# Causal attention rebuilt on 64-row products, chunks of one head group and half the queries, and three shared bank pairs

## The edit

- The q and k stacks hold two heads on the two halves of the partitions: head pairs (even, odd) at rows 0 to 63 and 64 to 127, 61 rows for the a pass and 64 for the b pass. Each product of 125 or 128 rows becomes one of 61 or 64 rows, the two heads of a pair one after the other into two neighbouring banks.
- Masks are products of a shifted identity with a table, in two pieces of 64 rows for each head. Their tables are built by GpSimd during the first expert FFN (31 selections of at most 320 columns; not shown).
- A chunk is one group and half of the queries: 16 chunks a stage; in the second batch the later half comes first. The maxima make one round trip a chunk, issued by SyncE.
- Projections, transposes, a pass, b pass and output tiles all take turns on three pairs of banks (0 to 5); the mixed values alternate between banks 6 and 7. One reduction covers the two heads of a pair. The order of the work comes from a small plan that follows VectorE and ScalarE.
- In the front, TensorE subtracts each bf16 part from the projection in the bank by a product with minus the identity, and ScalarE keeps all three parts; each part is stored once for each product row block that holds it. Six stacks are held, filled by halves.
- The turned tile of attention values is kept by ScalarE, not VectorE.

```diff
-ROW_MAX = P - 3
+HALF = P // 2
+ROW_MAX = HALF - 3
 GH = 4
...
-O_BANKS, A_BANKS = (4,), (5, 6, 7)
-RING = 3
+SLOTS, O_BANKS = 3, (6, 7)
+RING = 6
+N_TABLES = 31
 
 
...
+        order = [1, 2, 0, 3] if windowed else list(range(NG))
+        chunks = [(NG * b + k, b, order[k], c) for b in range(B) for c in ((0, 1) if b == 0 else (1, 0)) for k in range(NG)]
...
+        front = [("xt", 0), ("proj", 0), ("xt", 1), ("sub", 0, 0), ("sub", 0, 1), ("proj", 1), ("v", 0), ("sub", 1, 0), ("xt", 2),
+                 ("sub", 1, 1), ("v", 1), ("proj", 2), ("xt", 3), ("sub", 2, 0), ("proj", 3), ("sub", 2, 1), ("v", 2),
+                 ("sub", 3, 0), ("v", 3), ("sub", 3, 1)]
+        schedule = [(ev[0], ev) for ev in front]
+        TURN_NS, PV_LAG, LATE_NS = 7500, 3, 1500
+        units = [u for k in range(len(chunks)) for u in max_units(k)]
+        steps = [st for k in range(len(chunks)) for st in exp_steps(k)]
...
+        bank_of = lambda slot: 2 * (slot % SLOTS)
...
+            def store(hx):
+                b, half = divmod(hx, 2)
+                for r in range(3):
+                    for w, which in ((0, Q_PARTS), (1, K_PARTS)):
+                        sp.wait_ge(part[r], 2 * hx + w + 1)
+                        for c in range(NPROD):
+                            if which[c] == r:
+                                sp.dma_start(scratch[b, w, :, HD * c:HD * c + HD, cols(half)],
+                                             parts[b][:, 2 * half + w, r, :]).then_inc(stored[hx], 16)
...
+                for w, dst in ((0, qs), (1, ks)):
...
+                        sp.dma_start(dst[rows_of(odd, NPROD * HD), r, :, cols(half)], src[odd][:, :, cols(half)]).then_inc(stacked[half][r], 16)
+
+            store(0)
+            stack(0, 0)
+            store(1)
+            for gi in range(1, NG):
+                stack(gi, 0)
+            for gi in range(NG):
+                stack(gi, 1)
+            store(2)
+            store(3)
+            for gi in range(NG, RING):
+                stack(gi, 0)
+                stack(gi, 1)
+            for k, (gi, b, gr, c) in enumerate(chunks):
+                if 2 * NG < k <= 2 * NG + 2 * NG - RING:
+                    later = RING + k - 2 * NG - 1
+                    sp.wait_ge(scored, last_step[later - RING] + 1)
+                    stack(later, 0)
+                    stack(later, 1)
+                sp.wait_ge(max_step, 3 * k + 3)
+                if k:
+                    sp.wait_ge(max_stacked, 32 * k)
+                sp.dma_start(scratch_max[k].rearrange("r p q -> p r q"), np3[:, k % 2, :, :]).then_inc(max_stored, 16)
+                sp.wait_ge(max_stored, 16 * k + 16)
+                by_head = scratch_max[k].rearrange("r (h o i) q -> o r h (i q)", o=2, i=4)
+                for odd in range(2):
+                    at = HALF * odd + ROW_MAX
+                    sp.dma_start(qs[at:at + 3, gi % RING, :, cols(c)], by_head[odd]).then_inc(max_stacked, 16)
+            sp.wait_ge(max_stacked, 32 * len(chunks))
...
+            def mask(bank, at, table, pieces):
+
+
+                for n, (half, lo, hi) in enumerate(pieces):
+                    for odd in range(2):
+                        rows = rows_of(odd, HALF)
+                        mm(ps[:, bank + odd, at + lo:at + hi], g.eye[rows, 1 + half - odd, :], table[rows, 1 + half - odd, lo:hi],
+                           n == 0, True, skip_group_check=True)
...
+            def subtract(slot, hx, r):
+                b, half = divmod(hx, 2)
+                for w in range(2):
+                    pe.wait_ge(part[r], 2 * hx + w + 1)
+                    mm(ps[:, bank_of(slot) + w, :], g.neg16[:, :], parts[b][:, 2 * half + w, r, :], False, True,
+                       skip_group_check=True).then_inc(subtracted[r], 1)
...
+                    _, k, pair, q, kc = unit
+                    stack_ready(k)
+                    r = chunks[k][0] % RING
+                    n = min(BANK, P * (q + 1) - BANK * kc)
+                    diag = kc == q // 4
                     if diag:
-                        mm(ps[:, bank, n - P:n], g.ident16[:, :], g.mask_qk[:, :], True, True)
-                    last = mm(ps[:, bank, 0:n], qs[0:ROW_MAX, r, h, P * q:P * q + P], ks[0:ROW_MAX, r, h, BANK * c:BANK * c + n],
-                              not diag, True, skip_group_check=True)
+                        mask(bank, n - P, g.mask_q, ((0, 0, P), (1, HALF, P)))
+                    for odd in range(2):
+                        rows = rows_of(odd, ROW_MAX)
+                        last = mm(ps[:, bank + odd, 0:n], qs[rows, r, pair, P * q:P * q + P], ks[rows, r, pair, BANK * kc:BANK * kc + n],
+                                  not diag, True, skip_group_check=True)
                 elif kind == "win":
-                    _, gi, i, h0 = unit
-                    r = gi % RING
-                    pe.wait_ge(stacked[r], 16 * 2 * NPROD * (gi // RING + 1))
+                    _, k, i = unit
...
+                    r = chunks[k][0] % RING
                     k0, k1 = win_keys(i)
                     n = k1 - k0
...
                     for h in range(2):
-                        last = mm(ps[:, bank, n * h:n * h + n], qs[0:ROW_MAX, r, h0 + h, P * i:P * i + P],
-                                  ks[0:ROW_MAX, r, h0 + h, k0:k1], False, True, skip_group_check=True)
+                        for odd in range(2):
+                            rows = rows_of(odd, ROW_MAX)
+                            last = mm(ps[:, bank + odd, n * h:n * h + n], qs[rows, r, h, P * i:P * i + P], ks[rows, r, h, k0:k1],
+                                      False, True, skip_group_check=True)
                 elif kind == "turn":
...
                     q0 = max(BANK * c, P * kb)
                     off = q0 - BANK * c
-                    for j in range(2):
-                        h = 2 * pair + j
-                        diag = kb >= 4 * c
-                        if diag:
-                            mm(ps[:, bank + j, off:off + P], g.ident16[:, :], g.mask_kq[:, :], True, True)
-                        last = mm(ps[:, bank + j, off:BANK], ks[0:P, r, h, P * kb:P * kb + P], qs[0:P, r, h, q0:BANK * c + BANK],
+                    diag = kb >= 4 * c
+                    if diag:
+                        mask(bank, off, g.mask_k, ((1, 0, P), (0, 0, HALF)))
+                    for odd in range(2):
+                        rows = rows_of(odd, HALF)
+                        last = mm(ps[:, bank + odd, off:BANK], ks[rows, r, pair, P * kb:P * kb + P], qs[rows, r, pair, q0:BANK * c + BANK],
                                   not diag, True, skip_group_check=True)
                 last.then_inc(scored, 1)
...
+            def keep_part(slot, hx, r):
+                b, half = divmod(hx, 2)
+                for w, col in ((0, col_bq), (1, col_bk)):
+                    if r == 0:
+                        act.wait_ge(proj, 2 * hx + w + 1)
+                    else:
+                        act.wait_ge(subtracted[r - 1], 2 * hx + w + 1)
+                    act.activation(parts[b][:, 2 * half + w, r, :], ps[:, bank_of(slot) + w, :], ACT.Identity,
+                                   bias=g.cols[:, col:col + 1]).then_inc(part[r], 1)
+
...
+                    _, k, pair, q, kc = unit
+                    n = min(BANK, P * (q + 1) - BANK * kc)
+                    dve.tensor_reduce(mx[:, k % 2, kc, 2 * pair:2 * pair + 2, q % 4], ps[:, bank:bank + 2, 0:n], AX.X, ALU.max).then_inc(a_used, 1)
                 elif kind == "win":
```

More of the change, by code:

```diff
@@ L337, in _ @@
             sp.wait_ge(g.fill_set, 2)
[L338 to L343, removed]
+            for stack, k, end in ((g.qs, 0, ROW_MAX), (g.ks, 1, HALF)):
+                for odd in range(2):
+                    rows = slice(HALF * odd + NPROD * HD, HALF * odd + end)
+                    blocks = stack[rows, :, :, :].rearrange("p r h (c s) -> p (r h c) s", s=BANK)
+                    src = g.fill[rows, k:k + 1, :].to_broadcast(list(blocks.shape))
+                    sp.dma_start(blocks, src).then_inc(g.stacks_filled, 16)
+            sp.wait_ge(g.stacks_filled, 16 * 4)
         @block.tensor
@@ L712, in causal_attention @@
         ot = mixed[:, :].rearrange("p (b g s) -> p b g s", b=B, g=NG)
[L713 to L716, removed]
+        parts = [mixed[:, NG * S * b:NG * S * b + 4 * 3 * BANK // 2].bitcast(BF16).rearrange("p (j r s) -> p j r s", r=3, s=BANK)
+                 for b in range(B)]
@@ L717, in causal_attention @@
+        mx = t("mx", [P, 2, 2, GH, 4])
+        nr, np3 = t("nr", [GH * 4, P]), t("np3", [GH * 4, 2, 3, P], BF16)
         rden, an, att = t("rden", [P, 2, H]), t("an", [P, 2, P]), t("att", [P, 2, P])
[L718 to L721, removed]
+        proj, part = s("proj"), [s(f"part{r}") for r in range(3)]
@@ L722, in causal_attention @@
+        subtracted = [s(f"subtracted{r}") for r in range(2)]
+        stored = [s(f"stored{hx}") for hx in range(NC)]
+        v_full, v_ready = s("v_full"), s("v_ready")
```

(208 more changed lines are left out.)

394 lines of the change are left out of this document (187 added, 207 removed).

## The computation

```python
def _attend(q, k, v, mask):          # L0_attn_b; L1_attn_b is the same with the causal mask alone
    scores = jnp.einsum('bhqd,bhkd->bhqk', q, k) * HEAD_DIM ** (-0.5)
    scores = jnp.where(mask[None, None], -jnp.inf, scores)
    w = jax.nn.softmax(scores, axis=-1)
    return jnp.einsum('bhqk,bhkd->bhqd', w, v)
...
x = x + _L0_attn_b_ref(_layernorm(x, axis=-1), ...)   # windowed and full heads, then an expert FFN
...
x = x + _L1_attn_b_ref(_layernorm(x, axis=-1), ...)   # all heads full, then a routed FFN
```

## Where the time went without the edit

| what | value |
|---|---|
| time, median of 3 runs | 1281.89 us (1279.37 to 1284.19) |
| the profiled execution's own time | 1287.82 us |
| its span | 1285.8 us |
| TensorE busy (PE) | 1109.6 us, 86% |
| VectorE busy (DVE) | 813.6 us, 63% |
| ScalarE busy (ACT) | 578.4 us, 45% |
| granted TensorE clock, mean | 0.942 |
| reduction of maxima, causal stage (L1090 cb_mx) | 191.7 us, x384 |
| exponentials of the causal stage (L1054: cb_pt, xn, xt) | 51.8 us for cb_pt; 67.4 for xn and 61.5 for xt over both stages |

### Its profile

One profiled execution on the slowest core, in us unless ns is written; L12 is line 12 of the kernel. 1 busy time (PEld: TensorE's weight loads), 2 busy tenths in 40 slices (PEclk: granted clock), 3 DMA queues, 4 the chain that ended last, 5 costly groups with the idle time before them and its releaser, 6 DMA issues. The chain is left out here.

```text
span 1285.8 us, 23066 instructions
## 1 busy us (share of the span) xinstructions
PE 1109.6 (86%) x8286; PEld 796.1 (62%) x8339; DVE 813.6 (63%) x2778; ACT 578.4 (45%) x862; POOL 89.3 (7%) x121
## 2 busy tenths in 40 slices
PE   4797767888988766999999767999999969999997
PEld 2475644555556555999999533444444348999996
DVE  6895576648634555666555689777887256555653
ACT  2454332452444333454544312666456745445441
POOL 5240210000000100000000100000000000000000
PEclk9898878999998886999999878999999999999999
DMA  4304051212004200000000050111100000000001
GB/s 123 75 2 135 1 151 38 40 35 46 3 5 134 66 1 1 1 1 1 1 2 1 25 147 3 28 28 27 28 19 11 3 1 1 1 1 1 1 2 34
DMA packets 36648, 39.26 MB, mean 31 GB/s; under 512 B 3506, under 2 KB 25903, under 8 KB 36491
## 3 DMA queue, kind: packets, MB, share of 16 engines
q1 hardware_dynamic: 35515, 37.00, 11.6%
q0 software_dynamic: 1024, 0.79, 0.3%
HBM read 26.18 MB, written 7.73 MB: 26 GB/s over the span
## 5 line engine op out<-in xcount | busy, mean ns | idle before, releaser
L1537 DVE SCALAR_TENSOR_TENSOR r_z<-ps,r_comb,r_z 128x128 f32<-128x128 f32 x512 | 159.5, 342 | 170.0 <-issue 136.9
L1312 PEld LDWEIGHTS ps<-e_w,r_ht 128*128 128x128 f32 x2048 | 247.7, 192 | 10.9
L1312 PE MATMUL ps<-e_w,r_ht 128*128 128x128 f32 x2048 | 248.5, 275 | 0.0
L1090 DVE TENSOR_REDUCE cb_mx<-ps 128x1 f32<-128x512 f32 (+3 forms) x384 | 191.7, 551 | 39.3 <-PE ps L887 37.7
L1312 PE MATMUL ps<-r_xs,e_w 128*128 128x512 f32 x768 | 212.8, 413 | 0.0
L1395 ACT ACTIVATE r_ht<-ps 128x1024 f32<-128x1024 f32 x128 | 129.7, 1023 | 178.5 <-PE ps L1312 176.6
L887 PE MATMUL ps<-ks,qs 125*128 125x512 bf16 (+4 forms) x672 | 177.4, 315 | 3.1 <-DVE ab_mx L1090 1.2
L1312 PEld LDWEIGHTS ps<-r_xs,e_w 128*128 128x128 f32 x768 | 137.9, 193 | 23.5
L887 PE MATMUL ps<-qs,ks 128*128 128x128 bf16 (+4 forms) x809 | 144.0, 270 | 7.7 <-DMA qs<-scratch_max 4.2
L887 PEld LDWEIGHTS ps<-ks,qs 125*128 125x128 bf16 x672 | 67.5, 102 | 42.1 <-DVE cb_mx L1090 13.6
L1054 ACT ACTIVATE cb_pt<-ps 128x1024 f32<-128x1024 f32 (+2 forms) x64 | 51.8, 810 | 89.7 <-PE ps L887 89.1
(11 more groups left out here) (319 smaller groups left out, 1605.3 us busy)
## 6 DMA issues: line engine op xcount, KB each, us to landing
f_w<-in_L_ffn_w SPq DMA_DIRECT2D x16, 512.0 KB, 7.5
qs<-scratch SPq DMA_DIRECT2D x96, 64.0 KB
ks<-scratch SPq DMA_DIRECT2D x96, 64.0 KB
scratch<-ab_mixed SPq DMA_DIRECT2D x8, 384.0 KB, 3.1
scratch<-cb_mixed SPq DMA_DIRECT2D x8, 384.0 KB, 3.1
ks<-fill SPq DMA_DIRECT2D x3, 640.0 KB
qs<-fill SPq DMA_DIRECT2D x3, 616.0 KB
x<-n_L_attn_a_hidden_states SPq DMA_DIRECT2D x4, 256.0 KB, 3.5
```

Source lines behind the costliest of these rows:

```text
L1090: dve.tensor_reduce(mx[:, gi % 2, c, h, q:q + 1], ps[:, bank, 0:n], AX.X, ALU.max).then_inc(a_used, 1)
L1312: mm = lambda o, l, r, a=True, z=True: pe.matmul(o, l, r, start=a, stop=z)
L1537: dve.scalar_tensor_tensor(z[:, ti, :], ps[:, 4 + k % 2, P * i:P * i + P], comb[:, n % 2, i, e // EG, e % EG:e % EG + 1], z[:, ti, :], ALU ...
```

## Expected

It took TensorE to set the pace in windowed and causal attention, VectorE close behind and taking over after the change. Sum: 1282 - 30 - 35 = about 1215 us; likeliest 1212 us, range 1172 to 1252 us.

## On the chip

The edit cost 2.5% of the run time.

| what | before | after |
|---|---|---|
| time, median of 4 runs | 1283.0 us | 1316.7 us (1312.9 to 1318.7) |
| ratio after to before | | 1.025, 95% interval 1.020 to 1.030 |
| the profiled execution's own time | 1287.8 us | 1312.9 us |
| its span | 1285.8 us | 1311.1 us |
| TensorE, VectorE, ScalarE busy | 1110, 814, 578 us | 1049, 768, 595 us |

The kernel got slower, although TensorE and VectorE have less to do. From the first bf16 part kept to the last transpose of the mixed values, the windowed stage took 219.1 us before (161.4 to 380.5) and 223.7 us after (158.1 to 381.8). The causal stage took 317.1 us before (731.6 to 1048.7) and 345.1 us after (728.6 to 1073.7). The rest of the span is some 7 us shorter.

What follows compares the result with a forecast made beforehand.

Steps and rivals of the forecast that it cites:

- 30 us in the causal stage: Causal attention: 270 us for 300, so 30 us less, with VectorE taking over from TensorE as the pace.
- 35 us in the windowed one: Windowed attention: fewer reductions, halved products, fewer stalls and a shorter tail, taken together as 35 us less.
- front of about 25 us: Causal stage: the stretch ahead of VectorE's 227 us, counted as about 25 us.
- the earlier first chunk: The first chunk starting earlier, a gain already in the stage sums, with no size of its own.
- Two row halves overlap: Score products of two heads on the array's row halves overlap; 372 ns of busy time at 512 columns would nearly halve.
- strongest way to a slower kernel: Row halves do not overlap; 500 more masks cost about 90 us, ending near 1360 us; any slower result had chance 0.09.
- 500 masks at 220 ns: Without overlap, some 500 more masks at 220 ns queue on the already full engine, about 90 us.
- 200 us of VectorE work in the causal chunks at 88% use: Causal stage: VectorE's work about 200 us, its use about 88% with three shared bank pairs in order, giving 227 us.
- The tail: End of the causal stage: 18 us in place of 40, as the last chunk is a short one.
- the three pairs: Causal stage: all work shares three bank pairs in order, given as a reason for VectorE's use of about 88%.
- the masks as no cheaper: Windowed stage: the mask of 316 ns becomes two overlapped pairs, no cheaper.

## Looking back

### Why the forecast of a faster kernel was wrong

The forecast was about 1212 us, 70 us less than before, from 30 us in the causal stage and 35 us in the windowed one. Measured were 1316.7 us, 34 us more than before. Of the 105 us between them, 56 us are a wait that the forecast did not have, 36 us a causal stage that did not get shorter, and 9 us a windowed stage that gained less.

**The main cause of the slower kernel is a step that the forecast did not have: the order of SyncE's issues.** The change gives the round trips of the row maxima to SyncE and puts them behind all 48 stores of parts (8 before) and the stacks of six groups. The first chunk's maxima were ready at 759.05 us; SyncE sent them at 787.0 us. TensorE waited for them for 26.9 us there and for 29.5 us in the windowed stage, 56 us in all, and VectorE and ScalarE, which wait for TensorE, stood still with it. With only these trips put back on GpSimd, the kernel took 1260.4 us, 0.982 of the kernel before (0.979 to 0.984): the 56 us went, and the slower kernel became a faster one. The diff showed the loop of the trips behind the stores; the forecast counted a "front of about 25 us", took "the earlier first chunk" for a gain and never asked at what time SyncE would come to that chunk. The DMA engines were 0.58 to 0.70 busy in that stretch, but they were not the reason: sent from GpSimd's queue beside DMA engines that were 0.72 to 0.78 busy, the first maxima were in use 7.1 us later.

The Trainium skill, DMA: Bandwidth & Descriptors, section "Issuing engines are not separate DMA queues", says that spreading issues over engines saves only the sequencers' time to issue, which it calls usually small. The first half agrees with these runs. The second does not fit here once transfers stand in line: a store took 0.60 us to issue against 2.4 us to its landing, but 24 of them with the 16 loads of stacks behind them made 23.5 us of the 28 us between the maxima being ready and their trip.

**Two row halves overlap, as forecast.** A 512-column product has 217 ns of busy time for 372 ns before. With the trips on GpSimd, two such products took 0.61 us at a granted clock of 0.50; with both heads on the same row half they took 1.04 us at the same clock, and the kernel took 1611 us instead of 1260 us, at a clock of 0.50 to 0.59 in most of the causal stage. The forecast's strongest way to a slower kernel, no overlap, is not what happened (its 500 masks at 220 ns would be 110 us, not the 90 us given). The engine as a whole gained less than the single product: in the causal chunks TensorE's busy time times its clock, an estimate of its work, fell from 231 to 202 us. The Trainium skill, TensorE: Matmul & The Clock Gate, section "Part 3: Packing small matmuls — row/col tiling", has it that products in different row groups of the array run at the same time; the 0.61 us against 1.04 us agree.

**VectorE's work was right, its use was not.** The forecast took 200 us of VectorE work in the causal chunks at 88% use, 227 us. Measured with the trips on GpSimd: 204 us of work at 71%, 288 us, in place of 211 us at 82%, 257 us, before the change. This is the mis-sized term, 61 us. The tail went about as forecast, 14 us where it had been 39 us (18 and 40 were forecast), and the front took 22 us (25 were forecast), so the stage as a whole came out 6 us longer and not 30 us shorter. The sum had a slip of its own: its 270 us hold a front of 25 us, while the 300 us that it set against them begin at 745 us, near the end of the front (731 to 753 us). On like terms 318 us stood before, and the same forecast would have been 48 us less. Its two gains also give 1217 us, not 1212 us. The chunks of the kernel before and its tail, then the chunks and the tail of the kernel with the trips on GpSimd (length, busy PE, PEld, DVE, ACT, POOL, clock, DMA share, GB/s):

```profile
753.00:1010.00 257.00, 235.87 (x1830) 103.66 (x1849) 210.74 (x477) 132.75 (x172) 8.48 (x15) 0.98 0.12 26
1010.00:1049.00 39.00, 35.91 (x309) 16.43 (x309) 7.89 (x35) 26.72 (x37) 0.53 (x1) 1.00 0.01 2
```

```profile
722.00:1010.00 288.00, 229.31 (x2538) 84.90 (x2538) 203.88 (x322) 154.16 (x208) 26.45 (x48) 0.88 0.13 34
1010.00:1024.00 14.00, 11.81 (x153) 5.61 (x145) 2.49 (x12) 9.62 (x19) 0.00 (x0) 1.00 0.02 3
```

What holds the use down is, as far as the runs go, the hand-over through the banks that TensorE fills and VectorE and ScalarE empty. Three bank pairs now serve all work, where the kernel before had three single banks for the maxima and two pairs for the scores. In the causal chunks TensorE's weight loads waited for VectorE to free a bank for 57.7 us before the change and for 86.3 us with the trips on GpSimd, with fewer reductions; with reductions of half the length it was 35.0 us:

```profile
PEld ps L887 <- DVE cb_mx L1090: 57.7, 142, 1.2
PEld ps L972 <- DVE cb_mx L1233: 86.3, 116, 1.7
PEld ps L972 <- DVE cb_mx L1233: 35.0, 79, 1.1
```

Against the 1260.4 us of the kernel with the trips on GpSimd, two pairs took 120 us more for the same work; all masks left out, a thousand products fewer in the causal chunks, 5 us less; half-length reductions, which took 72 us off VectorE in the causal chunks, 58 us less in all; another rule for choosing the pair, 1 us less. So VectorE's work alone does not set the pace, and the number of pairs and how long each is held bear on it. The run without masks speaks against TensorE's work as the pace but does not rule it out, as the clock fell in it from 0.88 to 0.80; with two pairs it fell too, to 0.77. The forecast had named the three pairs, but its 88% came from no row and lay above the 82% of the kernel before. That the fall from 82% to 71% is wholly due to the pairs is not shown. The granted clock fell in the chunks from 0.98 to 0.88, and what that cost by itself was not separated; no layout with more banks for the maxima and no other order of TensorE's instructions was tried.

The Trainium skill, TensorEngine Tiling (Array Packing), section "PSUM Bottleneck", says that tiling speeds TensorE up but not the emptying of PSUM (the banks), which may become the limit. The trace agrees: a 512-column product has 217 for 372 ns of busy time, while emptying two banks takes VectorE 1218 ns for 1370 ns, and the stage gained nothing.

**The windowed stage gained 26 of the 35 us forecast, once the wait was gone.** With the trips on GpSimd it went from 219.1 to 192.7 us. Its masks of 320 columns did get cheaper: for four heads they are four pieces of 117 ns of busy time, 468 ns, where they were two of 315 ns, 630 ns. The forecast had the masks as no cheaper, which was wrong by some 8 us of busy time over the 48 places. No run was spent on the 9 us that are missing, nor on the rest of the span, which got 7 us shorter in the changed kernel (3.3 ahead of the windowed stage, 4.3 between the stages).

### What to carry to other kernels

When small latency-bound transfers move to the queue that also issues the bulk ones, write down when that engine's program reaches the first of them, against the time at which its data is ready; issue time per transfer times the number ahead is often enough. Halving the cost of one engine's products bought nothing in a stage where that engine waited for its neighbours to free banks: price a stage by how many buffers each reader has and how long it holds one, and take the use from a run, not from a guess.

### What the runs showed of the hardware that was not expected

- A granted clock near the lower level can go with a TensorE that the records show as busy: with both heads on one row half, TensorE was busy 98.9 us of 100 at a granted clock of 0.53, and 48.35 of 50 at 0.50.
- Taking products away can lower the clock: without masks the clock of the causal chunks fell from 0.88 to 0.80, and 1,010 products fewer took only 7 us off TensorE's busy time.
- A small round trip to DRAM, from the store's issue to the end of the load's issue, took 5.3 us on GpSimd's queue (731.20 to 736.52 us) beside DMA engines that were 0.72 to 0.78 busy, and 4.1 us on SyncE's (787.01 to 791.11 us). TensorE started on the result 7.1 and 5.7 us after the store's issue (738.31 and 792.67 us).
